# Layer 2 scores by 32x64 tiles instead of masked 128x64 ones, with two Q products moved in TensorE's order

### Which function is being tuned?

```python
scale = HIDDEN ** (-0.5)                       # 384 ** -0.5
q = (x @ Wq.T).reshape(b, n, NUM_HEADS, HEAD)  # 12 heads of 32
k = (x @ Wk.T).reshape(b, n, NUM_HEADS, HEAD)
v = (x @ Wv.T + bv).reshape(b, n, NUM_HEADS, HEAD)
bias = (spatial_encoding + edge_encoding)[:, None]   # adj + adj
scores = jnp.einsum('bqhd,bkhd->bhqk', q, k) * scale + bias
...
p = jax.nn.softmax(scores, axis=-1)
out = jnp.einsum('bhqk,bkhd->bqhd', p, v).reshape(b, n, h)
return out @ Wo.T + bo
```

### Which lines change?

The heads' 32 rows of Q and K are now used as they are: each head of each graph is one matmul with 32 contraction rows and 64 output rows, from row group i of the array into PSUM bank i; the masks and the masked copies of K are gone. Q, K and their copies out of PSUM carry the square root of the scale, so the scores need only the bias added. The addition of the bias and the maximum of a tile are apart: both additions come first, the maxima behind the low parts of ctx. On TensorE the first Q unit stands ahead of the ctx transposes and the second ahead of the attention output. On ScalarE `take_q` of the first unit stands ahead of `ctxt_high`, on VectorE `xt_low` ahead of `take_ctx`. Since the four banks hold both tiles' scores, one semaphore count covers both.

```diff
@@ -1134,17 +1133,20 @@
     VW = DH1 + 1
     VE = H1 // 2 * VW
     S = H1 * NODES
+    ROWS = P // DH1
+    QK_SCALE = (0.5 * SCALE1) ** 0.5
     with ExitStack() as ctx:
         def sb(name, shape, dt=F32):
             return ctx.enter_context(nc.sbuf_tensor(name, shape, dt))
 
         one = [ctx.enter_context(nc.psum_tensor(f"b_bank{i}", [P, 512], F32)) for i in range(4)]
-        two = [ctx.enter_context(nc.psum_tensor(f"b_banks{i}", [P, 1024], F32)) for i in range(2)]
+        four = ctx.enter_context(nc.psum_tensor("b_banks", [P, 4, 512], F32))
+        two = [four[:, 2 * t:2 * t + 2, :].rearrange("p b c -> p (b c)") for t in range(TILES)]
         QK_BANK = (1, 0, 2)
         V_BANK, PV_BANK, TURN_BANK = (3, 1), (2, 0), (3, 2)
 
         W = {n: shared["W"][n.lower()] for n in ("Wq", "Wk", "Wv", "Wo")}
-        ident, mask = shared["ident"], shared["mask"]
+        ident = shared["ident"]
         half, eps_ln, bv = shared["half"], shared["eps_ln"], shared["bv"]
 
         res, y, normed = (sb(f"b_{n}", [P, TILES, D]) for n in ("res", "y", "normed"))
@@ -1153,8 +1155,7 @@
         v_pairs = sb("b_v_pairs", [P, GB, 2 * VE])
         v_nat = sb("b_v_nat", [P, TILES, 2 * VE])
         v_by_head = v_nat[:].rearrange("p t (r h c) -> p t h r c", r=2, c=VW)
-        q = sb("b_q", [P, KT, GROUP])
-        k_blocks = sb("b_k_blocks", [P, GB, NB1, NODES])
+        qk_t = sb("b_qk", [P, 2 * KT, GROUP])
         score, prob, pt = (sb(f"b_{n}", [P, TILES, S]) for n in ("score", "p", "pt"))
         ctxt = sb("b_ctx", [P, TILES, D])
         unused = sb("b_unused", [P, TILES, D])
@@ -1269,25 +1270,27 @@
                             [W["Wv"][j][:, k, :] for j in range(2)], k == 0, k == KT - 1)
                 r.then_inc(v_mm, 1)
 
-            def scores(g, t, back):
-                if t == 0:
-                    pe.wait_ge(q_done, 2 * (g + 1))
-                    pe.wait_ge(k_done, g + 1)
+            def scores(g, back):
+                pe.wait_ge(q_done, 2 * (g + 1))
+                pe.wait_ge(k_done, g + 1)
                 if not back:
                     pe.wait_ge(*free["y2_done"])
                 if back:
-                    pe.wait_ge(pt_done, TILES * (g - 1) + t + 1)
-                for k in range(KT):
-                    b0, b1_, h = SPAN1[k]
-                    for s in range(2):
-                        n = TILES * t + s
-                        r = pe.matmul(two[t][64 * s:64 * s + 64, h * NODES:(h + b1_ - b0) * NODES],
-                                      q[:, k, n * NODES:(n + 1) * NODES],
-                                      k_blocks[:, n, b0:b1_, :].rearrange("p b n -> p (b n)"),
-                                      start=True, stop=True, skip_group_check=True)
+                    pe.wait_ge(pt_done, TILES * g)
+                for t in range(TILES):
+                    for k in range(KT):
+                        for i in range(ROWS):
+                            row = slice(32 * i, 32 * i + 32)
+                            for s in range(2):
+                                nodes = slice((TILES * t + s) * NODES, (TILES * t + s + 1) * NODES)
+                                at = (KT * t + k) * NODES
+                                r = pe.matmul(four[64 * s:64 * s + 64, i, at:at + NODES], qk_t[row, k, nodes],
+                                              qk_t[row, KT + k, nodes], start=True, stop=True, skip_group_check=True)
                 r.then_inc(s_mm, 1)
 
             def turn_p(g, t):
+                if t == 0:
+                    pe.wait_ge(biased, TILES * (g + 1))
                 pe.wait_ge(exp_done, TILES * g + t + 1)
                 wait(pe, y_done, TILES * (g - 1) + t + 1)
                 for h in range(H1 // 2):
@@ -1319,8 +1322,8 @@
 
             def attn_out(g, t, front):
                 pe.wait_ge(ctxt_lo, TILES * g + t + 1)
-                if front:
-                    pe.wait_ge(biased, TILES * (g + 1) + t + 1)
+                if front and t == 0:
+                    pe.wait_ge(biased, TILES * (g + 2))
                 for k in range(KT):
                     r = mm3(two[t][:, 0:D], [ctx_t[j][:, t, k * P:(k + 1) * P] for j in range(2)],
                             [W["Wo"][j][:, k, :] for j in range(2)], k == 0, k == KT - 1)
@@ -1340,18 +1343,18 @@
                     for t in range(TILES):
                         pv(b, t, front)
                 if front:
-                    for t in range(TILES):
-                        scores(g, t, back)
+                    scores(g, back)
+                if front and more:
+                    qk(g + 1, 0)
                 if back:
                     for t in range(TILES):
                         turn_ctx(b, t, front)
                 if front and more:
-                    qk(g + 1, 0)
+                    qk(g + 1, 1)
                 if back:
                     for t in range(TILES):
                         attn_out(b, t, front)
                 if front and more:
-                    qk(g + 1, 1)
                     qk(g + 1, 2)
                 if front:
                     for t in range(TILES):
@@ -1373,17 +1376,10 @@
                                xt_raw.rearrange("p (n k j) -> p k n j", k=KT, j=32), ACT.Copy).then_inc(xt_hi, 1)
 
             def take_q(g, u):
-                wait(act, s_mm, TILES * g)
+                wait(act, s_mm, g)
                 act.wait_ge(qk_mm, 3 * g + u + 1)
-                bank = one[QK_BANK[u]]
-                if u == 0:
-                    act.activation(q[:, 0:2, :].rearrange("p k n -> p (k n)"), bank[:], ACT.Copy).then_inc(q_done, 1)
-                    return
-                act.activation(q[:, 2, :], bank[:, 0:GROUP], ACT.Copy)
-                for b in range(*SPAN1[0][:2]):
-                    r = act.activation(k_blocks[:, :, b, :], bank[:, GROUP:2 * GROUP].rearrange("p (g n) -> p g n", g=GB),
-                                       ACT.Copy, scale=mask[:, b:b + 1])
-                r.then_inc(q_done, 1)
+                act.activation(qk_t[:, 2 * u:2 * u + 2, :].rearrange("p k n -> p (k n)"), one[QK_BANK[u]][:], ACT.Copy,
+                               scale=QK_SCALE).then_inc(q_done, 1)
 
             def keep_v(g, t):
 
@@ -1472,15 +1468,9 @@
 
             def take_k(g):
                 dve.wait_ge(qk_mm, 3 * g + 3)
-                wait(dve, s_mm, TILES * g)
-                for k in (1, 2):
-                    b0, b1_, _h = SPAN1[k]
-                    wide_k = [P, GB, b1_ - b0, NODES]
-                    r = dve.tensor_tensor(
-                        k_blocks[:, :, b0:b1_, :],
-                        one[QK_BANK[2]][:, (k - 1) * GROUP:k * GROUP].rearrange("p (g n) -> p g n", g=GB).unsqueeze(2).broadcast_to(wide_k),
-                        mask[:, b0:b1_].unsqueeze(1).unsqueeze(3).broadcast_to(wide_k), ALU.mult)
-                r.then_inc(k_done, 1)
+                wait(dve, s_mm, g)
+                dve.tensor_scalar(qk_t[:, 4:6, :].rearrange("p k n -> p (k n)"), one[QK_BANK[2]][:], QK_SCALE, None,
+                                  ALU.mult).then_inc(k_done, 1)
 
             def take_v(g, t):
                 dve.wait_ge(v_mm, TILES * g + t + 1)
@@ -1490,18 +1480,22 @@
                                   one[V_BANK[t]][:, 0:D].rearrange("p (h r d) -> p h r d", r=2, d=DH1),
                                   bv[:].rearrange("p (h r d) -> p h r d", r=2, d=DH1), ALU.add).then_inc(v_done, 1)
 
-            def soften(g, t):
-
-                s = score[:, t, :].rearrange("p (h n) -> p h n", h=H1)
-                dve.wait_ge(s_mm, TILES * g + t + 1)
+            def add_adj(g, t):
+
                 if t == 0:
+                    dve.wait_ge(s_mm, g + 1)
                     dve.wait_ge(adj_loaded, 16 * (g + 1))
                 wait(dve, shifted, TILES * (g - 1) + t + 1)
-                dve.scalar_tensor_tensor(out=s, in0=two[t][:, 0:S].rearrange("p (h n) -> p h n", h=H1), scalar=0.5 * SCALE1,
-                                         in1=adj_in[:, t, :].unsqueeze(1).broadcast_to([P, H1, NODES]),
-                                         op0=ALU.mult, op1=ALU.add).then_inc(biased, 1)
+                dve.tensor_tensor(score[:, t, :].rearrange("p (k i n) -> p k i n", k=KT, i=ROWS),
+                                  four[:, :, S // ROWS * t:S // ROWS * (t + 1)].rearrange("p i (k n) -> p k i n", k=KT),
+                                  adj_in[:, t, :].unsqueeze(1).unsqueeze(1).broadcast_to([P, KT, ROWS, NODES]),
+                                  ALU.add).then_inc(biased, 1)
+
+            def find_max(g, t):
+
                 dve.wait_ge(biased, TILES * g + t + 1)
-                dve.tensor_reduce(smax[:, t, :], s, AX_X, ALU.max).then_inc(maxed, 1)
+                dve.tensor_reduce(smax[:, t, :], score[:, t, :].rearrange("p (h n) -> p h n", h=H1), AX_X, ALU.max).then_inc(
+                    maxed, 1)
 
             def find_magnitude(g, t):
 
@@ -1553,18 +1547,20 @@
                 if front:
```

(36 more changed lines are left out.)

### Where does the old version spend its time?

One profiled execution on the slowest core, in us unless ns is written; L12 is line 12 of the kernel. 1 busy time (PEld: TensorE's weight loads), 2 busy tenths in 40 slices (PEclk: granted clock), 3 DMA queues, 4 the chain that ended last, 5 costly groups with the idle time before them and its releaser, 6 DMA issues.

```text
span 2034.2 us, 46192 instructions
## 1 busy us (share of the span) xinstructions
PE 1960.5 (96%) x16192; PEld 1881.2 (92%) x16192; DVE 1389.9 (68%) x2622; ACT 1130.7 (56%) x2454; POOL 415.3 (20%) x555
## 2 busy tenths in 40 slices
PE   6599999999999999999999999997999999999997
PEld 5589999999999999999999999987999999999996
DVE  6647767666766767666766767655776776777676
ACT  4346555655566555655566555634555555565565
POOL 3012112121212112121212112121121221222122
PEclk8799999999999999999999999998999999999999
DMA  7524444444444444434444444434322222222221
GB/s 189 147 79 118 105 134 107 123 106 125 114 120 117 107 131 107 125 105 125 114 121 116 109 128 108 116 81 108 86 69 76 83 75 72 81 78 68 81 83 58
DMA packets 268787, 213.52 MB, mean 105 GB/s; under 512 B 142928, under 2 KB 251216, under 8 KB 268752
## 3 DMA queue, kind: packets, MB, share of 16 engines
q1 hardware_dynamic: 268752, 213.06, 39.1%
HBM read 120.34 MB, written 79.69 MB: 98 GB/s over the span
## 4 chain that ended last, share of the span: by engine, by line
PE 93%; DVE 2%; DMA 2%; issue 1%; SPq 1%; ACT 1%; POOL 0%; ACTq 0%; POOLq 0%; DVEq 0%
PE a_bank L406 58%; PE b_bank L1242 15%; PE b_banks L1242 5%; PE b_banks L1284 4%; PE a_bank L477 3%; PE b_bank L1307 2%; PE a_bank L462 2%; PE b_banks L1294 2%; PE b_bank L1317 1%; DMA a_hid_stage<-in_L_gnn_w 1%; SPq L247 1%; DMA a_work<-x_turned 1%; DMA x_turned<-a_work 0%; DMA a_work<-in_L_gnn_wk 0%; DVE xt_lo L793 0%
## 5 line engine op out<-in xcount | busy, mean ns | idle before, releaser
L406 PE MATMUL a_bank<-a_x1t_hi,a_w_hi 128*128 128x256 f32 x1152 | 327.4, 284 | 9.8 <-DVE a_x1t_lo L808 8.3
L406 PE MATMUL a_bank<-a_x1t_hi,a_w_lo 128*128 128x256 f32 x1152 | 323.9, 281 | 0.0
L406 PE MATMUL a_bank<-a_x1t_lo,a_w_hi 128*128 128x256 f32 x1152 | 323.9, 281 | 0.0
L658 ACT ACTIVATE a_work<-a_bank,a_b 128x256 f32<-128x256 f32 x384 | 159.9, 467 | 234.3 <-PE a_bank L406 233.9
L823 DVE TENSOR_TENSOR a_hid_lo<-a_work,a_hid_hi 128x512 fp32r<-128x512 f32 x192 | 130.7, 694 | 192.7 <-ACT a_hid_hi L663 192.7
L406 PE MATMUL a_bank<-a_w_hi,a_hid_hi 128*128 128x384 f32 x768 | 258.2, 336 | 0.0
L406 PE MATMUL a_bank<-a_w_hi,a_hid_lo 128*128 128x384 f32 x768 | 258.2, 336 | 0.0
L406 PE MATMUL a_bank<-a_w_lo,a_hid_hi 128*128 128x384 f32 x768 | 258.0, 336 | 0.0
L406 PEld LDWEIGHTS a_bank<-a_x1t_hi,a_w_hi 128*128 128x128 f32 x1152 | 220.0, 191 | 18.7 <-issue 9.9
L406 PEld LDWEIGHTS a_bank<-a_x1t_lo,a_w_hi 128*128 128x128 f32 x1152 | 220.6, 191 | 0.0
L406 PEld LDWEIGHTS a_bank<-a_x1t_hi,a_w_lo 128*128 128x128 f32 x1152 | 219.4, 190 | 0.0
(11 more groups left out here) (162 smaller groups left out, 5666.4 us busy)
## 6 DMA issues: line engine op xcount, KB each, us to landing
a_work<-in_x SPq DMA_DIRECT2D x64, 384.0 KB, 3.2
p_turned<-a_work SPq DMA_DIRECT2D x256, 64.0 KB, 1.8
a_work<-p_turned SPq DMA_DIRECT2D x32, 512.0 KB, 3.2
xt_raw<-in_xT SPq DMA_DIRECT2D x32, 384.0 KB, 3.9
ctx_turned<-a_work SPq DMA_DIRECT2D x256, 48.0 KB, 1.7
a_work<-ctx_turned SPq DMA_DIRECT2D x32, 384.0 KB, 3.1
x_turned<-a_work SPq DMA_DIRECT2D x256, 48.0 KB, 1.7
a_work<-x_turned SPq DMA_DIRECT2D x32, 384.0 KB, 3.9
```

The costliest lines, as they stand in the source:

```text
L406: r = pe.matmul(out, lhs[a], rhs[b], start=first and n == 0, stop=last and n == 2)
L658: r = act.activation(silu[:, p % 2, s * GROUP:(s + 1) * GROUP], A[p % 3][:, s * GROUP:(s + 1) * GROUP], ACT.Silu, bias=b1[:, m:m + 1])
```

### How long did it take before?

| what | value |
|---|---|
| time, median of 3 runs | 2038.37 us (2036.07 to 2038.49) |
| the profiled execution: its own time, its span | 2036.05 us, 2034.2 us |
| TensorE matmul busy (PE) | 1960.5 us, 96% |
| VectorE busy (DVE) | 1389.9 us, 68% |
| ScalarE busy (ACT) | 1130.7 us, 56% |
| GpSimd busy (POOL) | 415.3 us, 20% |
| mean granted TensorE clock | 0.983 |
| one step of layer 2 (first V matmul to the next step's) | 1700.71 to 1719.65 us |

### What was expected?

The prediction took TensorE to bound the kernel: from 2038 us it took 43 us for shorter score stages in 32 steps of layer 2 and added 3 us for seams and stray waits, giving 1998 us, between 1972 and 2042.

### Faster or slower?

Change in run time: -1.7%.

The changed kernel takes 2002.93 us (median of 4, 2000.57 to 2004.22) against 2037.22 us before (median of 4, one run more than in the table of the time before): ratio 0.9833, 95% interval 0.9816 to 0.9851, so 34 us or 1.7% faster. The profiled execution took 2003.69 us.

What follows compares the result with a forecast made beforehand.

Steps and rivals of the forecast that it cites:

- TensorE bounds the kernel, so its stream is what counts: Whole kernel: TensorE holds 93% of the chain that ended last; a nanosecond off its layer 2 step counts 32 times.
- The new stage takes 1.35 us, 14 ns a record: Layer 2's score stage: 96 records of 64 columns replace 24 of 256 taking 2.69 us, saving 1.3 us a step.
- estimated limit of 6.6 ns: Score stage: 64 x 0.83 / 8 ns a record if four row groups overlap as well, 0.64 us for the stage.
- the 30 ns that the old trace showed: Value products before: 48 records of 66 columns in 1.45 us, outputs alternating between two column halves.
- 3 us for seams (changes from one tile shape to another) and stray waits: Whole kernel: 3 us added to the forecast time for seams between tile shapes and stray waits.
- The softmax chain ends about 1 us ahead of the P transposes: Layer 2's step: maxima start about 3 us later, yet maxima, shifts and exponential still end about 1 us ahead.
- The moved Q products fill TensorE while VectorE works: Layer 2's step: two moved Q products occupy TensorE while VectorE divides ctx and adds the bias; no size given.
- 2038 - 43 + 3 = 1998 us: Whole kernel: time before, less 1.3 us in each of 32 score stages, plus 3 us for seams and stray waits.
- The chances: faster 0.70, the same 0.11: Whole kernel: chances given to the outcome, with slower at 0.19.

### Why was the prediction right in layer 2 and short of a term in layer 1?

The main cause of the outcome: in layer 2's score stage matmuls that stand in four different 32-row groups of the array overlap. The same 6144 columns take 1.18 us instead of 2.69 us in each of 32 steps, 48 us; seams, layer 1 and the addresses take back the rest, to a gain of 34 us. With every score matmul put into one row group, and nothing else changed, the stage took 2.95 us and the kernel 2088.5 us; with two groups by turns they took 1.56 us and 2014.6 us.

- *TensorE bounds the kernel, so its stream is what counts.* Right. It held 92% of the last chain after the change, and a sum of its stages gives layer 2's gain to within 1 us.
- *The new stage takes 1.35 us, 14 ns a record, between an estimated limit of 6.6 ns and the 30 ns that the old trace showed.* Right in kind, a little cautious: 1.18 us, 12.3 ns. It was an interpolation between bounds far apart, so its nearness is in part luck. The Trainium skill, "TensorE: Matmul & The Clock Gate", in its part on packing small matmuls, says that a weight load overlaps with matmuls in flight only when the row group differs. The runs agree in the trend, 30.7 ns with one row group, 16.2 with two by turns, 12.3 with four, but not with the word "only": six neighbours at a time in one group took 18.1 ns, and over the changed kernel, most of whose matmuls use all the rows, weight loads are busy 94% of the span beside matmuls at 96%. By the same part's figure of about 4 ns from one packed tile's start to the next, the 96 records would need an estimated 0.4 us plus one duration; the measurement, 1.18 us, decides.
- *3 us for seams (changes from one tile shape to another) and stray waits.* About right. Taken on the kernel with the addresses put back: P times V in front of the new stage grew by 0.10 us, the Q and K products by 0.08 us, and the ctx transposes shrank by 0.06: 0.12 us a step, 3.8 us. The Trainium skill, "TensorEngine Tiling (Array Packing)", "Key Properties", says that a change of the tiling mode drains the engine; the 0.10 us fits that, without proving it.
- *The softmax chain ends about 1 us ahead of the P transposes.* Right: in the step from 1689.77 us the second exponential ended at 1705.12 us, the transposes began at 1706.21 us.
- *The moved Q products fill TensorE while VectorE works.* Right, but the sum gave it no number, and it needed one. With the new tiles and the old order the kernel took 2023.8 us, only 12 us less than before; with the new order and the old tiles 2035.5 us, nothing less. So the same order is worth nothing beside the old tiles and 22 us (34 - 12) beside the new ones, about half of what the change gains where the addresses are put back (42 us): a stage that is shortened no longer hides the VectorE work beneath it (the second ctx tile, then the low part of x, which ends 1.26 us behind the scores).
- *2038 - 43 + 3 = 1998 us.* The step that failed is this sum's silence on layer 1: it took everything outside layer 2's step as unchanged. Layer 2 gained 40.4 us by the starts and spans (630.9 to 590.5 us), just the 40 us forecast. Layer 1 lost 8.1 us: layer 2 began at 1411.4 instead of 1403.3 us. The removed mask tile moved every tile of layer 1 behind it down by 64 bytes. With an unused tile of that size put back, layer 2 began at 1403.8 us and the kernel took 1993.2 us. That layer 2 came out so exactly is luck in part, as errors offset each other within it: the stage gained 5 us more than forecast, seams took 3.8 us, and the shifted addresses another 3 us (0.10 us a step). The 8 us of layer 1 remain. The miss in time is only 5 us because the sum starts from 2038, 0.8 us above the median before, and the two profiled executions stand 1.2 us below and 0.8 us above their medians.
- *The chances: faster 0.70, the same 0.11.* The forecast time is itself only 2.0% below the one before. A change of 1.7%, clear of noise as it is, counts as the same where 2% is asked of faster, so the outcome is one to which little chance was given.

### What carries over to other kernels?

For small contractions count the streamed columns, and then how many row groups and column halves neighbouring matmuls stand in: here a block mask and four 32-row groups streamed the same columns, and the groups made them 2.3 times as fast when the row group changed from pair to pair, 1.5 times with six matmuls in a row in one group, and not at all with one group. When a stage of the bounding engine is to shrink, list what the other engines finish beneath it and move independent work into the gap in the same change; either part alone may show little. When a change adds or removes an on-chip tile, even an unused one, compare the stages that it did not touch, and put a pad in its place if they differ.

### What did the runs show that I had not expected?

- *64 bytes of address are worth 8 to 10 us of 2000.* The 27 matmuls of layer 1's Q go from 3.20 to 3.24 us, V goes the other way (3.27 to 3.23), and one block of 54 from 6.25 to 6.46 us, though later blocks of the same operands keep their 2.12 us for 18. In that block both operands moved by the same 64 bytes, so their distance did not change. Why the place matters stays open; that the address is the cause is shown by the kernel with the unused tile put back, in which these four stages of layer 1 are those of before to within 0.001 us.
- *The score stage starts fast and slows.* By the starts in the trace, with all matmuls in one row group two records start within 7 ns and the next two 58 ns after them, through nearly the whole stage; with two groups it is four records every 58 ns. With four groups it is eight (7.3 ns a record, near the 6.6 ns estimated as the limit), but only for the first 32 of the 96; the rest come at 11.8 ns each. Hence 1.3 times from two groups to four, and not 2. What slows the stage after 32 records was not tried.
- *A stage in one row group can cost the clock.* Behind the 2.9 us of matmuls in one row group, in 20 of the 30 steps from 1445 us on, the granted clock fell. The windows of that kernel (us, busy, PEclk, DMA share, GB/s):

```profile
1690.78:1693.72 2.94, 2.94 (x100) 1.00 0.13 29
1693.72:1695.70 1.98, 1.98 (x13) 0.54 0.25 59
1695.70:1697.49 1.79, 1.79 (x12) 0.56 0.16 37
1697.49:1699.00 1.51, 1.51 (x16) 1.00 0.00 0
```

In the score stage it was 1.00 (2.4 GHz), then 0.54 to 0.56, near the lower level of 1.2 GHz, and the 18 matmuls of Q took 3.76 us instead of 2.26, although TensorE had work without a gap. From 1420 to 1980 us the mean was 0.94 there and 0.99 with two or four row groups. The slow Q products alone lost 27 us in those 20 steps; with them that kernel was 86 us slower than the changed one, and not only 32 x 1.77 = 57 us.
